# A last network with its inner rows on the partitions, in two halves of 512 tokens

### Which function is being tuned?

```python
def _L1_ffn_ref(x, mix_kernel, W1, b1, W2, b2, Wo1, bo1, Wo2, bo2, gamma, beta):
    # P = 9 paths, D = 128, DM = 32
    x_mixed = _mix(x, mix_kernel)       # three neighbouring tokens, one factor a feature
    h = jnp.einsum('bsd,pdm->bspm', x_mixed, W1) + b1
    stacked_paths = jnp.einsum('bspm,pmd->bspd', h, W2) + b2
    scores = jnp.tanh(x_mixed @ Wo1 + bo1) @ Wo2 + bo2
    idx = jnp.argmax(scores, axis=-1)
    weights = jax.nn.one_hot(idx, P, dtype=stacked_paths.dtype)
    collapsed = jnp.einsum('bspd,bsp->bsd', stacked_paths, weights)
    return _layernorm(x + collapsed, gamma, beta)
...
x = x + _L1_ffn_ref(_layernorm(x, axis=-1), L1_ffn_mix_kernel, L1_ffn_W1, ...)
```

### What was edited?

The first product of the last network now has the weights stationary and 512 tokens streaming, in three chunks of rows (128, 128 and 96) and two halves of tokens, so that inner values lie on the partitions. ScalarE adds the biases and applies tanh as it copies out of the banks. The nine marks of a token (0 or 1) are turned in bf16, and a product with a constant of zeros and ones spreads each mark over its 32 rows; VectorE multiplies that product, read from the bank, by the inner values. The second product has the second weights stationary and streams 512 tokens; its result is turned back in four transposes a half. The normalisations, the mixing, the choosing and the end are all issued by halves. ScalarE takes over the copies after the attention and after the first transposes. GpSimd makes the constants in the attention before, and the loads of this stage's weights wait for that. The old bodies of the functions are in the listing above; the diff shows the new ones.

```diff
+    def constants(self, pool, link, nc, g):
+
+        nc.gpsimd.memset(self.w1[:, HW:HW + DM], 0.0).then_inc(self.cleared, 1)
+        link(nc.gpsimd.memset(self.b1[:, :], 0.0))
+        nc.gpsimd.memset(self.b1[DM:DM + PATHS, 2:3], 1.0).then_inc(self.cleared, 1)
+        rows = self.path_rows[:, 0:HW]
+        link(nc.gpsimd.memset(rows, 1.0))
+        link(nc.gpsimd.affine_select(out=rows, in_=rows, compare_op=ALU.is_ge, fill=0.0, base=0,
+                                     pattern=[[1, HW]], channel_multiplier=-DM))
+        nc.gpsimd.affine_select(out=rows, in_=rows, compare_op=ALU.is_ge, fill=0.0, base=DM - 1,
+                                pattern=[[-1, HW]], channel_multiplier=DM).then_inc(self.cleared, 1)
+        nc.gpsimd.tensor_copy(self.path_rows[:, HW:HW + PATHS], g["identb"][0:PATHS, 0:PATHS]
+                              ).then_inc(self.cleared, 1)
...
+        (w1[:, HW + DM:HW + 2 * DM], a["L1_ffn_Wo1"]),
+        (b1[:, 0:2], a["L1_ffn_b1"].rearrange("p m -> (p m)")[0:2 * P].rearrange("(c k) -> k c", k=P)),
+        (b1[0:DM, 2:3], a["L1_ffn_b1"].rearrange("p m -> (p m)")[2 * P:HW].rearrange("(k o) -> k o", o=1)),
+        (b1[2 * DM:3 * DM, 2:3], a["L1_ffn_bo1"].rearrange("(k o) -> k o", o=1)),
...
             for u in range(UNITS):
                 split_maxima(u)
+                if u == 0:
+                    g["last"].constants(pool, link, nc, g)
...
+
+        HID_BANK = [(2, 3, 6), (4, 5, 7)]
+        CHUNKS = (2, 0, 1)
+
...
+            for h in range(HALVES):
+                pool.wait_ge(x_ready, h + 1)
+                nc.gpsimd.tensor_tensor(xb[:, of_half(h), :], x[:, of_half(h), :],
+                                        w.gb[:, 1:2, :].to_broadcast([P, HT, D]), ALU.add).then_inc(xb_ready, 1)
...
         @block.tensor
...
+            def hidden(h):
+                pe.wait_ge(mix_ready, h + 1)
+                for c in CHUNKS:
+                    pe.matmul(ps[HID_BANK[h][c]][0:ROWS_OF[c], :], w.w1[:, c * P:c * P + ROWS_OF[c]],
+                              mixT[:, tokens(h)], start=True, stop=True).then_inc(hid_ready, 1)
+
+            def scores(h):
+                pe.wait_ge(tanh_ready, h + 1)
+                for t in tiles(h):
+                    mm = pe.matmul(ps[h][:, t % HT * PATHS:(t % HT + 1) * PATHS], hidT[2 * DM:3 * DM, h, 2, (t % HT) * P:(t % HT + 1) * P],
+                                   w.wo2[2 * DM:3 * DM, :], start=True, stop=True)
+                mm.then_inc(score_ready, 1)
+
+            def turn_marks(h):
+                pe.wait_ge(mark_ready, h + 1)
+                for t in tiles(h):
+                    mm = pe.transpose(ps[h].bitcast(BF16)[0:PATHS, t % HT * P:(t % HT + 1) * P], mark[:, t, :], identb[:, :])
+                mm.then_inc(mark_turned, 1)
+
+            def spread_marks(h):
+                pe.wait_ge(markT_kept, h + 1)
+                pe.wait_ge(hid_kept, 3 * (h + 1))
+                for c in CHUNKS:
+                    pe.matmul(ps[HID_BANK[h][c]][0:KEPT_ROWS[c], :], w.path_rows[:, c * P:c * P + KEPT_ROWS[c]],
+                              markT[:, tokens(h)], start=True, stop=True).then_inc(mask_ready, 1)
+
+            def paths(h):
+                for i, c in enumerate(CHUNKS):
+                    pe.wait_ge(keptT_ready, 3 * h + i + 1)
+                    mm = pe.matmul(ps[HID_BANK[h][2]][:, :], w.w2[0:KEPT_ROWS[c], c, :],
+                                   keptT[0:KEPT_ROWS[c], h, c, :], start=(i == 0), stop=(i == 2))
                 mm.then_inc(path_done, 1)
+
+            def turn_paths(h):
+                pe.wait_ge(zT_kept, h + 1)
+                for t in tiles(h):
+                    mm = pe.transpose(ps[HID_BANK[h][0]][:, (t % HT) * P:(t % HT + 1) * P],
+                                      zT[:, t * P:(t + 1) * P], ident[:, :])
+                mm.then_inc(z_turned, 1)
+
+            hidden(0)
+            hidden(1)
+            scores(0)
+            scores(1)
+            turn_marks(0)
+            spread_marks(0)
+            turn_marks(1)
+            spread_marks(1)
+            paths(0)
+            paths(1)
+            turn_paths(0)
+            turn_paths(1)
 
         @block.scalar
         def _(act):
+            for h in range(HALVES):
+                act.wait_ge(on_turned, h + 1)
+                nc.scalar.activation(onT[:, tokens(h)], ps[h][:, :], ACT.Identity, bias=w.bv[:, 0:1]
+                                     ).then_inc(onT_kept, 1)
+            for h in range(HALVES):
+                act.wait_ge(var_ready, h + 1)
+                nc.scalar.activation(rstd[:, of_half(h)], rstd[:, of_half(h)], ACT.Sqrt).then_inc(std_ready, 1)
+            for h in range(HALVES):
+                act.wait_ge(y_turned, h + 1)
+                nc.scalar.activation(yT[:, 1 + h * BANK:1 + (h + 1) * BANK], ps[h][:, :], ACT.Copy).then_inc(yT_kept, 1)
...
+            for h in range(HALVES):
+                for i, c in enumerate(CHUNKS):
+                    act.wait_ge(hid_ready, 3 * h + i + 1)
+                    rows = 2 * DM if c == 2 else P
+                    if c == 2:
+                        nc.scalar.activation(hidT[rows:rows + DM, h, c, :], ps[HID_BANK[h][c]][rows:rows + DM, :], ACT.Tanh,
+                                             bias=w.b1[rows:rows + DM, c:c + 1]).then_inc(tanh_ready, 1)
+                    nc.scalar.activation(hidT[0:rows, h, c, :], ps[HID_BANK[h][c]][0:rows, :], ACT.Identity,
+                                         bias=w.b1[0:rows, c:c + 1]).then_inc(hid_kept, 1)
+            for h in range(HALVES):
+                act.wait_ge(path_done, h + 1)
+                nc.scalar.activation(zT[:, tokens(h)], ps[HID_BANK[h][2]][:, :], ACT.Copy).then_inc(zT_kept, 1)
+            for h in range(HALVES):
+                act.wait_ge(var2_ready, h + 1)
+                nc.scalar.activation(rstd[:, of_half(h)], rstd[:, of_half(h)], ACT.Sqrt).then_inc(std2_ready, 1)
 
...
+            def stats_of(src, h, ready):
+                for t in tiles(h):
+                    link.add(nc.vector.bn_stats(out=stats[:, t, :], in_=src[:, t, :]))
+                link.sync()
+                for t in tiles(h):
+                    link.add(nc.vector.bn_aggr(out=mv[:, t, :], in_=stats[:, t, :]))
+                link.sync()
+                nc.vector.tensor_scalar(rstd[:, of_half(h)], mv[:, of_half(h), 1], EPS, None, ALU.add).then_inc(ready, 1)
+
+            def attended(h):
+                dve.wait_ge(attn_ready, h + 1)
+                nc.vector.tensor_tensor(x[:, of_half(h), :], tiles_of(4 + h), x[:, of_half(h), :], ALU.add
+                                        ).then_inc(x_ready, 1)
+                dve.wait_ge(x_ready, h + 1)
+                stats_of(x, h, var_ready)
+
+            def normed(h):
+                dve.wait_ge(std_ready, h + 1)
+                link(nc.vector.reciprocal(rstd[:, of_half(h)], rstd[:, of_half(h)]))
+                for t in tiles(h):
+                    nc.vector.tensor_scalar(y[:, t, :], x[:, t, :], mv[:, t, 0:1], rstd[:, t:t + 1],
+                                            ALU.subtract, ALU.mult).then_inc(y_ready, 1)
+
+            def mixed(h):
+                first, n = h * BANK, BANK
+                dst = mixT[:, tokens(h)]
+                dve.wait_ge(yT_kept, 2)
+                link(nc.vector.tensor_scalar(dst, yT[:, 1 + first:1 + first + n], w.mixw[:, 1:2], None, ALU.mult))
+                link(nc.vector.scalar_tensor_tensor(out=dst, in0=yT[:, first:first + n], scalar=w.mixw[:, 0:1],
+                                                    in1=dst, op0=ALU.mult, op1=ALU.add))
+                nc.vector.scalar_tensor_tensor(out=dst, in0=yT[:, 2 + first:2 + first + n], scalar=w.mixw[:, 2:3],
+                                               in1=dst, op0=ALU.mult, op1=ALU.add).then_inc(mix_ready, 1)
+
+            def choose(h):
+                dve.wait_ge(score_ready, h + 1)
+                link(nc.vector.tensor_tensor(score[:, of_half(h), :], ps[h][:, 0:HT * PATHS].rearrange(
+                    "p (t e) -> p t e", e=PATHS), w.bo2[:, :, :].to_broadcast([P, HT, PATHS]), ALU.add))
+                for t in tiles(h):
+                    link.add(nc.vector.max(out=top[:, t, :], in_=score[:, t, :]))
+                link.sync()
+                for t in tiles(h):
+                    link.add(nc.vector.max_index(out=top_at[:, t, :], in_max=top[:, t, :], in_values=score[:, t, :]))
+                link.sync()
+                link(nc.vector.tensor_copy(best[:, of_half(h)], top_at[:, of_half(h), 0]))
+                nc.vector.tensor_tensor(mark[:, of_half(h), :],
+                                        iota[:, :].unsqueeze(1).to_broadcast([P, HT, PATHS]),
+                                        best[:, of_half(h)].unsqueeze(2).to_broadcast([P, HT, PATHS]), ALU.is_equal
+                                        ).then_inc(mark_ready, 1)
+
+            def keep_marks(h):
+                dve.wait_ge(mark_turned, h + 1)
```

(138 more changed lines are left out.)

70 lines of the change are left out of this document (23 added, 47 removed).

### What did one profiled run look like?

The page is one execution under the profiler, slowest core; times in us unless marked ns, Lnnn a source line. Parts: engine busy times, 40 slices in busy tenths (PEclk is TensorE's granted clock), DMA queues, the critical chain, the costliest instruction groups (busy, mean ns, idle before and its releaser), DMA issues. The chain is left out here.

```text
span 1520.2 us, 33554 instructions
## 1 busy us (share of the span) xinstructions
PE 1427.0 (94%) x13733; PEld 603.8 (40%) x13773; DVE 1225.8 (81%) x1667; ACT 1058.1 (70%) x1876; POOL 109.5 (7%) x220
## 2 busy tenths in 40 slices
PE   7999999699888799999999999999999999999956
PEld 3677878444445222232232222222222322322234
DVE  5666565644677999999999999999999999997044
ACT  1412211122345499999999999999999999999931
POOL 0000000300276200000000000000000000000010
PEclk9999999799999799999999999999999999999975
DMA  7822300011110100000000000000000000000000
GB/s 239 293 91 87 138 35 1 22 36 40 37 35 19 22 2 2 2 2 1 2 2 2 2 2 2 2 2 2 1 2 2 2 2 1 2 2 2 2 1 14
DMA packets 31752, 43.71 MB, mean 29 GB/s; under 512 B 4469, under 2 KB 27834, under 8 KB 30714
## 3 DMA queue, kind: packets, MB, share of 16 engines
q1 hardware_dynamic: 31610, 41.69, 8.2%
HBM read 41.16 MB, written 0.52 MB: 27 GB/s over the span
## 5 line engine op out<-in xcount | busy, mean ns | idle before, releaser
L1545 ACT ACTIVATE x_probs<-banks 128x512 f32<-128x512 f32 (+1 forms) x1632 | 876.4, 630 | 30.6 <-PE banks L1446 25.2
L1587 DVE TENSOR_REDUCE x_cmax<-banks 128x2 f32<-128x986 f32 x780 | 859.4, 1174 | 12.0 <-PE banks L1461 10.5
L1479 PE MATMUL banks<-x_probs,v_nat 128*9 128x256 f32 x6464 | 511.8, 384 | 3.0 <-ACT x_probs L1545 0.9
L1446 PE MATMUL banks<-x_qb,kT 64*128 64x512 bf16 (+1 forms) x1632 | 324.1, 379 | 3.7 <-ACT x_probs L1545 3.7
L1461 PE MATMUL banks<-kT,x_qa 64*128 64x493 bf16 x1560 | 300.5, 382 | 6.0 <-DVE x_cmax L1587 5.3
L1461 PEld LDWEIGHTS banks<-kT,x_qa 64*128 64x128 bf16 x1560 | 75.1, 93 | 338.9 <-DVE x_cmax L1587 262.9
L1446 PEld LDWEIGHTS banks<-x_qb,kT 64*128 64x128 bf16 (+1 forms) x1632 | 144.0, 94 | 99.9 <-ACT x_probs L1545 45.3
L1479 PEld LDWEIGHTS banks<-x_probs,v_nat 128*9 128x9 f32 x6464 | 96.9, 88 | 206.8 <-issue 178.6
L496 ACT ACTIVATE a_pr<-a_ms,a_nmax 128x6404 f32<-128x6404 f32 x8 | 45.1, 5641 | 148.4 <-DVE a_nmax L393 148.4
L420 DVE COPY a_pT<-banks 128x512 f32<-128x512 f32 (+1 forms) x104 | 69.0, 670 | 57.8 <-PE banks L305 57.8
L326 PE MATMUL banks<-a_pT,a_ctx 128*128 128x128 f32 (+1 forms) x816 | 109.7, 278 | 4.7 <-DVE a_pT L420 4.7
(11 more groups left out here) (239 smaller groups left out, 942.3 us busy)
## 6 DMA issues: line engine op xcount, KB each, us to landing
a_ms<-in_fside_1xSxS_dram SPq DMA_DIRECT2D x6, 3202.0 KB, 10.5
a_ms<-in_fside_1xSxS_dram SPq DMA_DIRECT2D x10, 512.0 KB, 5.5
a_chunk<-in_ctx_dram SPq DMA_DIRECT2D x12, 256.0 KB, 4.8
p_chunk<-in_ctx_dram SPq DMA_DIRECT2D x12, 256.0 KB, 3.2
a_ms<-in_fside_1xSxS_dram SPq DMA_DIRECT2D x1, 1154.0 KB, 7.1
m_w<-in_L_ffn_w_gate_dram SPq DMA_DIRECT2D x16, 64.0 KB, 1.8
m_w<-in_L_ffn_w_up_dram SPq DMA_DIRECT2D x16, 64.0 KB, 2.0
m_w<-in_L_ffn_w_down_dram SPq DMA_DIRECT2D x16, 64.0 KB, 1.9
```

The source lines that it names most:

```text
L1446: pe.matmul(bank[0:rows, :], kT[half, pair_of(u), kt * P:kt * P + rows], qb[half, u % 2, :], start=True, stop=True).then_inc(ring_ready, 1)
L1479: mm = pe.matmul(ps[ACC][at:at + HD + 1, first:first + n], vn[0:rows, kt, 2 * pair_of(u) + h, :], probs[0:rows, (u * KT + kt) % PB, h, fir ...
L1545: nc.scalar.activation(probs[0:rows, tile % PB, h, :], bank_of(item)[0:rows, :], ACT.Exp).then_inc(ring_done, 1)
L1587: nc.vector.tensor_reduce(cmax[:, u % 2, job // PIECES, job % PIECES, :], big[:, M_BANK + 2 * (n % 2):M_BANK + 2 * (n % 2) + 2, 0:PN], AX_ ...
```

### How long did it take before?

| | us |
|---|---|
| median of 3 runs | 1517.96 (1517.66 to 1520.9) |
| profiled execution, own time | 1522.0 |
| its span | 1520.2 |
| PE busy over the span | 1427.0 (94%) |
| DVE busy | 1225.8 (81%) |
| ACT busy | 1058.1 (70%) |
| mean granted TensorE clock, of full speed | 0.97 |

### What happened to the run time?

About level: a run takes 0.49% less time than it did.

| | before | after |
|---|---|---|
| median, us | 1520.91 (8 runs, 1517.66 to 1525.1) | 1514.14 (8 runs, 1513.03 to 1515.92) |
| ratio to before, 95% interval | | 0.9951 (0.9939 to 0.9964) |
| profiled execution, own time, us | 1522.0 | 1514.32 |
| its span, us | 1520.2 | 1512.6 |
| last stage begins at, us of the span | 1459.34 | 1458.68 |

The kernel is 6.8 us faster, outside the predicted range: 1514.14 us lies 2.1 us above its upper end. About 3 us of the 7.6 us between the predicted and the measured time are the starting point. The first three runs had a median of 1517.96 us, the eight have 1520.91, and the rows of the trace come from an execution of 1522.0. The kernel before has two usual times: of the 15 runs taken beside the first four experiments, four took 1517.8 to 1518.0 us at a mean granted TensorE clock of 0.973, the others 1519.7 to 1523.2 us at 0.969 to 0.971.

The account below looks back on a forecast made before the run. The last stage was taken as one chain of engines waiting in turn, costliest the 19.9 us loop by tile; 3.3 + 1.5 + 8.2 - 1.3 = 11.7 us saved gave 1506.5 us, range 1502.5 to 1512.

Parts of the forecast that it names:

- the part ahead: Before the first product: mixing one half alone saves 1.6 us, overlapping transposes with ScalarE copying 1.7; start near 1473.5, not 1476.83.
- the marks: Scores and choosing nearly unchanged, but halves overlap: marks ready near 1485 instead of 1489.6, 1.5 us more saved.
- The first product: First product of the last stage: 3072 columns streamed instead of 2560, 7 us against 6.45 before.
- The 1.5 us: Saving from overlapping halves in scores and choosing, with marks ready near 1485 instead of 1489.6.
- the next: Replacing the loop of turning, copying and multiplying by tile: about 11.7 us for 19.9, a gain of 8.2.
- The step that failed: Second product: six products of 512 columns, two at the low clock (1.7 us each), four at the high (0.85), 6.9 us.
- the mark spreading: Before the second product: spreading the marks, then six VectorE products at 0.69 us (4.1 us), only partly overlapping TensorE.
- the end: End of the last stage: loses about 1.3 us, as second-half statistics queue behind first-half scaling on VectorE.
- The feared way to slower: Clock low through both products (8 us back) and ScalarE table reloads, with a little new waiting: 1521.5 us; slower 0.02.
- that half: ScalarE reloads its function table between tanh and copies: five loads of 1.28 us.

Follow-up runs that it names:

- the first four experiments: Changed kernel, marks added not multiplied, 1514.34 us; changed kernel, only 128-row products, 1510.06; kernel before, marks added, 1517.88; kernel before, halves ahead of first product, 1520.12.

### Why was the prediction right in its direction and wrong in its size?

**The main cause.** The changed kernel gained 6.8 us (1520.91 to 1514.14) and not 11.7, because its second product ran at the low clock, 11.17 us where 6.9 were forecast. What it did gain comes in two parts of about the same size. By the two traces, the way from the stage's start to the last marks shrank from 29.8 to 25.6 us. The way from there to the sum with y, which was the old loop by tile, shrank from 20.4 to 16.6, and the end grew by 1.0.

The first part was tried alone. The kernel before, given only the halves in statistics, normalising and mixing, the copies on ScalarE, and GpSimd's bias sum moved ahead, took 1515.35 us beside 1521.33 (ratio 0.996, 0.9946 to 0.9974), about 6.0 us less. In its trace 3.7 us lie between the stage's start and the last marks (26.1 against 29.8). Another 2.3 lie in the old loop (18.2 against 20.4), where the clock rose near the end. That rise is nothing that the edit took out of the work, and the kernel before has such a time too: four of 15 runs took 1517.8 to 1518.0 us at a mean clock of 0.973, the others 1519.7 to 1523.2 at 0.969 to 0.971. So the two parts do not add up. The new form of the loop is worth 3.9 us against an old loop that stays at the low clock, and 1.6 against one whose clock rises late (16.6 against 18.2), less 1.0 at the end. The whole change is about 1 us ahead of its first part alone, which the two intervals cannot tell apart, and the new form of the loop was not run without the first part.

With the halves but with GpSimd's sum left in its place the kernel took 1520.12 us, 0.9994 (0.9981 to 1.0006). That does not show that the halves alone bring nothing. Eight of those ten runs had a mean clock of 0.969 or 0.970 and a median of 1520.3 us, where the kernel before has 1521.6 in its slower eleven; two had 0.974 and took 1515.9, where the kernel before has 1517.9. At like clocks that is 1.3 and 2.0 us, from few runs.

**Right: the part ahead and the marks.** The prediction saved 3.3 us up to the first product by mixing one half alone, and 1.5 up to the marks by overlapping halves. Measured from the stage's start, the first product came 3.2 us sooner and the last marks 4.1 us sooner. The first product was put at 7 us and took 6.93, with the clock rising on the way. What this step did not see is that it depended on GpSimd. With its 2.34 us operation left where it was, the first mixing pass took 1.43 us and not 0.49, and the first product began 15.3 us after the stage and not 14.2. The 1.5 us does not quite follow from its own times: marks at 1485 for 1489.6, less 3.3, is 1.3. And 1489.6 is when the first transposes begin; the marks were ready at 1489.1, which moves 0.5 us between this term and the next.

**The step that failed: the second product.** The prediction took two of its six products at the low clock and four at the high one, 6.9 us, since the first product with as many columns behaves so. It took 11.17 us, all but the last half microsecond at a granted clock of 0.50, 1.2 GHz, while TensorE was recorded busy throughout. The reason shown is the rows in use: two of the six products multiply 41 of 128 rows. Widened to 128 rows with zeros, the same product took 7.47 us, the clock rose to 2.4 GHz on the way, and the kernel took 1511.45 us (0.9931, 0.9914 to 0.9948), with a mean clock of 0.976 in all four runs against 0.973 in all eight of the changed kernel. With the first chunk of 128 rows taken twice in place of the narrow one it took 7.30 us, in one run. Zeros in the stream do not matter: with marks added instead of multiplied in, the product took 11.13 us and the kernel 1514.34. The narrow products also cost more in themselves. The estimate had 1.7 us for a product at the low clock, and full-height ones do take that: with no narrow product, weight loads at the low clock follow each other every 0.85 us, two to a product. Four of them leave 4.4 of the 11.17 us for the two narrow ones, 2.2 us each. That is an estimate from these figures; by it about 1 us of the 3.7 that padding saved is not the clock. Whether the narrow product itself costs this or the change between the two heights, no run tells.

The clock of the first product began at 0.50 after 2.9 us without work and stood at 1.00 in its last 3 us. The Trainium skill, page "TensorE: Matmul & The Clock Gate", section "What's actually happening", says of the gate: "the default state is throttled, and activity releases the throttle." The first product agrees. By that sentence, with the record of busy time taken for activity, the second product would have been released as the first was; the trace has 0.50 over 10.00 us that are recorded as 10.00 us busy, and the measurement decides.

**Right: the mark spreading and the end.** From the last marks to the second product it took 4.9 us, near what the prediction allowed for spreading, six VectorE products, their overlap and one set of transposes (11.7 us for the whole stretch less 6.9 for the product, which is 4.8; the transposes added 0.5 after the product). The end was to lose 1.3 us, because statistics of the second half queue behind the scaling of the first; it lost 1.0.

**The sum and the starting point.** The forecast was 3.3 + 1.5 + 8.2 - 1.3 = 11.7 us. Measured in the traces, the terms are 4.1 up to the marks, 3.9 and -1.0, together 7.0; the profiled spans differ by 7.6, with a stage that began 0.7 earlier. The second product alone accounts for 4.3 us of the miss (11.17 less 6.9). Another 3 us are not of the change: the forecast subtracted from 1517.96 us, and more runs of the kernel before put its median at 1520.91. Its median of three was one of the lower times, while the trace that the terms were read from was of an execution of 1522.0.

**The feared way to slower.** One half of it came true. The clock stayed low in the second product, though not in the first. ScalarE loads a function table three times in the stage, as before, and none between tanh and the copies with a bias, which alternate in the first product: that half did not happen.

What is open: why the old loop sometimes has a late rise of the clock and sometimes not, and why moving GpSimd's sum brought it in all five runs. The old loop too has products of 41 rows and short gaps, and neither was varied alone there. How few rows still let the clock rise was not tried.

### What carries over to other kernels?

A product that uses few of the 128 rows can keep TensorE at its low clock and make its neighbours of full height slow too: read the granted clock of the very stretch, and try padding the short contraction with zeros before estimating at the high clock (3.7 us of 11.2 here). Zeros as values cost nothing in the clock here; rows left out did. When halves or earlier copies bring VectorE's work forward, look at what GpSimd does at that new time, and move it out from under single-input passes over SBUF. A gain in front of a stage can be enlarged or hidden by the clock behind it, so test the parts of a restructuring alone, compare runs of like mean clock, and take the time before from enough runs.

### What did the runs show of the hardware?

- TensorE recorded 10.00 us busy in 10.00 us stayed at a granted clock of 0.50 with two of six products at 41 rows (11.17 us), and rose on the way with all at 128 rows (7.47 us). Values of zero in the stream made no difference (11.13 us without them).
- Among full-height products, an f32 product of 512 columns with 41 rows took about 2.2 us at the low clock against 1.7 with 128 rows (an estimate from 11.17 us for six and 0.85 us from one weight load to the next).
- GpSimd's 128x1024 sum holds a VectorE pass that scales one SBUF tile into another: 1.43 us instead of 0.49 for 512 columns, ending 0.28 us after GpSimd's operation (1472.21 against 1471.93). VectorE's copies out of a PSUM bank beside the same sum, in the kernel before, kept their 0.69 us. The Trainium skill, page "GPSIMD Engine Reference", section "1. Specifications", has the SBUF interfaces shared with VectorE, with contention for VectorE instructions in a two-port mode or with two SBUF inputs. The pass that was held has one SBUF tile as input and took 0.26 us more for 512 further columns (0.49 and 0.75), where the passes with two took 0.53 more (0.75 and 1.28); of the page's two cases that would be the two-port mode, which no trace here names.
